# GpSimd splits the second layer's query input; tiles and small items dealt anew

**Profile.** How to read it: one execution, slowest core, us unless ns; L and a number is a source line. 1 busy time by engine, 2 the same in 40 slices (tenths; PEclk the granted TensorE clock), 3 DMA queues, 4 the chain that set the end, 5 groups by cost and what they waited for, 6 DMA issues and landing times.

```text
span 261.7 us, 6823 instructions; the slowest of 8 cores (258.3 to 261.7 us)
## 1 busy us (share of the span) xinstructions
PE 236.5 (90%) x2088; PEld 143.4 (55%) x2088; DVE 202.5 (77%) x386; ACT 166.7 (64%) x213; POOL 80.6 (31%) x83
## 2 busy tenths in 40 slices
PE   5699998899999999979879989979999999999884
PEld 5565675565555555646655555645645445555442
DVE  4577879678779899899777899899879889886033
ACT  2553339676777676488546757578767577568970
POOL 8290596585229970142201000052141000100100
PEclk9999999999999999999988999999999999999999
DMA  5795069400664800000202000000022001010001
GB/s 129 243 240 103 1 147 245 96 13 11 194 132 105 186 19 5 2 14 5 71 23 63 23 4 20 4 12 9 12 84 71 4 12 24 3 54 22 21 24 40
DMA packets 11193, 16.28 MB, mean 62 GB/s; under 512 B 4296, under 2 KB 7688, under 8 KB 11160
## 3 DMA queue, kind: packets, MB, share of 16 engines
q1 hardware_dynamic: 10092, 13.15, 20.2%
q0 software_dynamic: 624, 1.64, 2.0%
q10 hardware_dynamic: 444, 1.06, 1.2%
HBM read 4.79 MB, written 0.52 MB: 20 GB/s over the span
## 4 chain that ended last, share of the span: by engine, by line
PE 66%; issue 9%; DMA 9%; DVE 9%; ACT 4%; POOL 1%; DVEq 1%; ACTq 0%; POOLq 0%; SPq 0%
PE ring L696 21%; PE po L825 20%; PE ps L802 10%; DVE negmax L1073 6%; PE ps L637 4%; DMA late<-w_qkv 4%; DMA q_stack<-q_split_next 3%; PE ring L657 3%; PE ring L645 3%; ACT probs L1004 2%; DMA q_stack<-q_split 1%; PE ps L728 1%; PE ring L673 1%; PE ring L704 1%; DVE nm_parts L1054 1%
## 5 line engine op out<-in xcount | busy, mean ns | idle before, releaser
L1073 DVE TENSOR_REDUCE negmax<-ring 128x1 f32<-128x512 f32 x256 | 162.3, 683 | 22.5 <-PE ring L696 20.9
L1004 ACT ACTIVATE probs<-ps 128x1024 f32<-128x1024 f32 x128 | 128.3, 1024 | 47.9 <-PE ps L802 47.1
L696 PE MATMUL ring<-k_stack,q_stack 64*128 64x512 f32 x256 | 94.9, 466 | 9.7 <-DVE negmax L1073 4.6
L802 PE MATMUL ps<-q_stack,k_stack 64*128 64x256 f32 x512 | 81.6, 307 | 2.5 <-ACT probs L1004 1.8
L696 PEld LDWEIGHTS ring<-k_stack,q_stack 64*128 64x128 f32 x256 | 41.9, 185 | 55.2 <-issue 53.2
L802 PEld LDWEIGHTS ps<-q_stack,k_stack 64*128 64x128 f32 x512 | 57.2, 186 | 9.9 <-issue 8.3
L825 PE MATMUL po<-probs,vx 128*32 128x256 f32 x768 | 55.6, 392 | 0.9 <-ACT o_raw L970 0.8
L825 PEld LDWEIGHTS po<-probs,vx 128*32 128x32 f32 x768 | 18.8, 109 | 17.4 <-issue 6.5
L1351 POOL TENSOR_TENSOR attn<-attn,dens 128x256 f32<-128x256 f32 x5 | 3.7, 731 | 64.4 <-DMA dens<-dinv 64.4
L825 PE MATMUL po<-probs,k_split 128*32 128x256 f32 x256 | 18.6, 388 | 0.0
L1285 POOL TENSOR_TENSOR rstd<-var,mhalf 128x2 f32<-128x2 f32 x4 | 2.9, 714 | 45.0 <-DVE var L1033 45.0
(11 more groups left out here) (129 smaller groups left out, 216.5 us busy)
## 6 DMA issues: line engine op xcount, KB each, us to landing
k_stack<-k_split SPq DMA_DIRECT2D x12, 256.0 KB, 4.1
k_stack<-k_split_next SPq DMA_DIRECT2D x9, 256.0 KB, 4.7
q_stack<-q_split SPq DMA_DIRECT2D x9, 128.0 KB, 2.4
attn<-o_raw SPq DMA_DIRECT2D x15, 64.0 KB, 2.0
q_stack<-q_split_next POOLq DMA_DIRECT2D x3, 256.0 KB, 6.8
q_stack<-q_split POOLq DMA_DIRECT2D x6, 128.0 KB, 2.4
dens<-dinv SPq DMA_DIRECT2D x20, 32.0 KB
probs<-ctxT SPq DMA_DIRECT2D x1, 512.0 KB, 6.2
```

The lines of the kernel that those rows point to most:

```text
L696: mm = nc.tensor.matmul(dst, q_stack[lane, 2 * g + j, at:at + P], k_stack[l][lane, 2 * g + j, BANK * kh:BANK * kh + BANK], start=True, sto ...
L802: mm = nc.tensor.matmul(ps[:, s % 2, i, HQ * j:HQ * j + HQ], k_stack[l][lane, 2 * g + j, P * kb:P * kb + P], q_stack[lane, 2 * g + j, HQ * ...
L1004: nc.scalar.activation(probs[:, s % PROBS, :], ps[:, s % 2].rearrange("p i n -> p (i n)"), ACT.Exp, scale=SCALE).then_inc(probs_ready, 1)
L1073: nc.vector.tensor_reduce(negmax[:, G % 2, kh, col:col + 1], src, AX.X, ALU.max, negate=True).then_inc(vector_emptied, 1)
```

**Timings so far.**

| what | before |
|---|---|
| median of 3 runs | 263.59 us (263.06 to 265.01) |
| profiled execution | 263.48 us, span of the slowest core 261.7 us |
| spans of the 8 cores | 258.3 to 261.7 us |
| granted TensorE clock, mean of a core | 0.980 to 1.000 |
| TensorE busy | 236.5 us (90%) |
| VectorE busy | 202.5 us (77%), of it 162.3 us in 256 maxima |
| ScalarE busy | 166.7 us (64%) |
| GpSimd busy | 80.6 us (31%) |
| two value blocks of layer 1 on VectorE | 1.9 us (1.0 + 0.9) |
| filler matmuls on `ones`, eight in a row | 1.09 us |

**Task.**

```python
# layer 0                                   # x: 512x256, context: 1024x256, 16 heads of 16
Q, K, V = query @ Wq.T + bq, ctx @ Wk.T + bk, ctx @ Wv.T + bv
scores  = einsum('bhqd,bhkd->bhqk', Q, K) / sqrt(16)
context = einsum('bhqk,bhkd->bhqd', softmax(scores), V)
x = layernorm(context @ W_o.T + b_o + query) * gamma + beta
# layer 1
xn = layer_norm(x, ln_gamma, ln_beta)
q = xn @ bit_quant(Wq).T + bq               # bit_quant: clip(round(W / mean|W|), -1, 1) * mean|W|
k, v = ctx @ bit_quant(Wk).T + bk, ctx @ bit_quant(Wv).T + bv
out = einsum(softmax(q k^T / 4), v)
return x + (out @ bit_quant(Wo).T + bo)
```

**Modification.** The high and low halves of the second layer's input (`split_x1`) are made by GpSimd for both halves of the queries. The tables are dealt anew: how many maximum tiles stand in each step (`TILES_OF`), how many items of a step go before the values (`BEFORE_VALUES`), which items follow the step's tiles (`AFTER_TILES`), the steps of small items, and how many filler matmuls stand ahead of an item (`BUSY_BEFORE`, `WARMING`). `TO_VECTOR` lists items that VectorE instead of ScalarE takes out of PSUM: four `maxT` and one value block are added to it.

```diff
-WARMING = 8
+WARMING = 10
...
-BETWEEN = ((4, ('sq1',)), (4, ('sk', 1, 0)), (7, ('sk', 1, 1)), ...
+BETWEEN = ((4, ('sq1',)), (4, ('sk', 1, 1)), (7, ('sk', 1, 0)), ...
...
-BEFORE_VALUES = '02022222240222200202222202022222040232220212221202022222020122220202222202022222000222220202222202022222020222120202222202012222'
+BEFORE_VALUES = '22122222241222202212222222122222241222222211222222120222221122212212222222122222201220222212222222122222221222222212222222112222'
...
-BUSY_BEFORE = {('xnT', 1): 1, ('q1', 1): 2, ('sq0',): 1, ('max', 0, 0, 0, 1, 0): 4, ('q0', 0): 2, ('xnT', 0): 1, ('sk', 0, 1): 1}
+BUSY_BEFORE = {('xnT', 1): 1, ('q1', 1): 3, ('max', 0, 0, 0, 1, 0): 4, ('q0', 0): 2, ('xnT', 0): 1, ('sk', 0, 1): 1, ('sq1',): 1, ('k', 1, 0, 0): 1, ('maxT', 8): 1, ('maxT', 0): 1, ('v', 0, 0): 2}
...
-TILES_OF = ("04031222402314222311223224031223",
-            "22230132201412241324131133130424",
-            "14021122104320242212004123240341",
-            "31402224023313230410000000020000")
+TILES_OF = ("04031223411322222213221413140132",
+            "24230122311302241324131133130423",
+            "14030032102430242222004223240231",
+            "32402224023213230330000100100000")
-GAM_STEP = 5
-K1_STEPS = (10, 12, 16, 20)
+GAM_STEP = 7
+K1_STEPS = (11, 12, 16, 20)
...
-QUANT_STEPS = (0, 9, 27, 27)
+QUANT_STEPS = (3, 14, 27, 30)
...
-SPLIT_BY_POOL = set()
+SPLIT_BY_POOL = {('x1', 0), ('x1', 1)}
...
-AFTER_TILES = {('xnT', 0), ('o', 1, 1), ('k', 1, 0, 1), ('o', 2, 1), ('k', 1, 1, 0), ('xnT', 1), ('o', 2, 0), ('o', 0, 1), ('q1', 1), ('bo', 0)}
+AFTER_TILES = {('o', 0, 1), ('q1', 1), ('v', 0, 3), ('xnT', 1), ('k', 1, 0, 0), ('q1', 0), ('xnT', 0), ('o', 1, 1), ('o', 2, 1)}
...
-TO_VECTOR = {('v', 1, 1), ('v', 1, 3)}
+TO_VECTOR = {('v', 1, 1), ('maxT', 4), ('v', 1, 0), ('v', 1, 3), ('maxT', 2), ('maxT', 9), ('maxT', 15)}
```

More of the change, by code:

```diff
@@ L59 @@
 FIRST_TILES = 24
-BETWEEN = ((4, ('sq1',)), (4, ('sk', 1, 0)), (7, ('sk', 1, 1)), (8, ('k', 0, 1, 0)), (11, ('q0', 1)), (14, ('v', 0, 0)), (16, ('k', 0, 1, 1)), (17, ('maxT', 0)), (19, ('v', 0, 1)), (22, ('v', 0, 2)))
+BETWEEN = ((4, ('sq1',)), (4, ('sk', 1, 1)), (7, ('sk', 1, 0)), (8, ('k', 0, 1, 0)), (11, ('q0', 1)), (14, ('v', 0, 0)), (16, ('k', 0, 1, 1)), (17, ('maxT', 0)), (19, ('v', 0, 1)), (22, ('v', 0, 2)))
 V0_STEP = 5
-MAXT_LEAD = (3, 3, 3, 3, 3, 3, 5, 3, 4, 3, 3, 3, 3, 3, 3)
-AHEAD = '22211240222112222221122222211222222112102121122221211222402112222221122222201422222112222221122222211222202112322221101223211222'
+MAXT_LEAD = (3, 3, 3, 3, 3, 3, 5, 3, 4, 4, 3, 3, 3, 3, 3)
@@ L66 @@
+AHEAD = '22211240222112222221122222211222222112102121122221211222402112222221102222201442222112222221122222211222202110322221101223221222'
 FIRST = 2
-BEFORE_VALUES = '02022222240222200202222202022222040232220212221202022222020122220202222202022222000222220202222202022222020222120202222202012222'
-VALUES_TAKEN = '00020202020202020211111111111111110202020202020202020202020202020202020202021111112011111111111111111111111102020202020202020202'
-BUSY_BEFORE = {('xnT', 1): 1, ('q1', 1): 2, ('sq0',): 1, ('max', 0, 0, 0, 1, 0): 4, ('q0', 0): 2, ('xnT', 0): 1, ('sk', 0, 1): 1}
+BEFORE_VALUES = '22122222241222202212222222122222241222222211222222120222221122212212222222122222201220222212222222122222221222222212222222112222'
@@ L75 @@
+VALUES_TAKEN = '00020202020202020211102111111111111102020202020202020202020202020202020202022011112011111111111111111111111102020202020202020202'
+BUSY_BEFORE = {('xnT', 1): 1, ('q1', 1): 3, ('max', 0, 0, 0, 1, 0): 4, ('q0', 0): 2, ('xnT', 0): 1, ('sk', 0, 1): 1, ('sq1',): 1, ('k', 1, 0, 0): 1, ('maxT', 8): 1, ('maxT', 0): 1, ('v', 0, 0): 2}
 BUSY_PLACED = (0, 1, 0, 0, 0, 0, 0, 0, 0, 0, 0, 0, 0, 0, 0, 0)
-TILES_OF = ("04031222402314222311223224031223",
-            "22230132201412241324131133130424",
-            "14021122104320242212004123240341",
-            "31402224023313230410000000020000")
+TILES_OF = ("04031223411322222213221413140132",
+            "24230122311302241324131133130423",
+            "14030032102430242222004223240231",
+            "32402224023213230330000100100000")
@@ L82 @@
 ABS_STEPS = (1, 3, 4, 5)
-GAM_STEP = 5
-K1_STEPS = (10, 12, 16, 20)
+GAM_STEP = 7
+K1_STEPS = (11, 12, 16, 20)
 V1_STEPS = (51, 51, 51, 51)
-QUANT_STEPS = (0, 9, 27, 27)
-BO_STEPS = (16, 83)
-RES_STEP = 11
-ADD_STEPS = (27, 30, 83, 90)
+QUANT_STEPS = (3, 14, 27, 30)
+BO_STEPS = (14, 85)
+RES_STEP = 13
+ADD_STEPS = (29, 31, 85, 87)
 COMPACT = ((0, 0), (1, 0), (2, 0), (2, 1), (3, 0))
-COMPACT_SOON = (3, 4, 6)
-COMPACT_INVERT, COMPACT_SPREAD, COMPACT_DIVIDE = (5, 6, 13)
-INVERT_AFTER = {(0, 1): (3, 4, 5, 6), (1, 1): (4, 4, 5, 6), (3, 1): (-9, -4, -4, -4)}
@@ L97 @@
-DIVIDE_AFTER = {(0, 1): (6, 7), (1, 1): (6, 7), (3, 1): (-3, -1)}
+COMPACT_SOON = (6, 3, 3)
+COMPACT_INVERT, COMPACT_SPREAD, COMPACT_DIVIDE = (5, 6, 16)
+INVERT_AFTER = {(0, 1): (4, 5, 5, 6), (1, 1): (4, 4, 5, 6), (3, 1): (-9, -5, -5, -4)}
+DIVIDE_AFTER = {(0, 1): (6, 7), (1, 1): (6, 6), (3, 1): (-4, -3)}
 O_AFTER = (7, 7, 11)
 STATS, STANDARD = ((8, 13), (10, 14))
-TURN, SPLIT_X1, PROJECT_Q1, SPLIT_Q1, STACK_Q1 = (15, 16, 17, 18, 17)
-SPLIT_BY_POOL = set()
+TURN, SPLIT_X1, PROJECT_Q1, SPLIT_Q1, STACK_Q1 = (15, 16, 17, 18, 18)
```

**Effect.** The kernel now needs 2.3% more time.

| | before | after |
|---|---|---|
| median of 5 runs | 263.30 us | 269.08 us (268.82 to 270.76) |
| ratio to before | | 1.0227, 95% interval 1.0179 to 1.0274 |
| profiled execution | 263.48 us | 268.93 us |
| spans of the cores in it | 258.3 to 261.7 us | 261.5 to 267.2 us |
| cores with a mean granted clock of 0.998 or more, mean span over the timed runs | 259.4 us (41 cores of 19 runs) | 262.4 us (4 cores of 5 runs) |

The kernel became 5.8 us slower. The last line parts the loss: cores that hardly ever ran at the low clock lost 3.0 us, and the rest goes with the clock of the slowest core, whose mean over the runs was 0.988 before and 0.970 after.

A forecast was written before the change was run, and what follows sets the result against it. TensorE was taken as the bound. Taking back 2 us of the 4.6 us of waits and the turn's hole together, less some 1 us for fillers and the later split, gave 1 us faster: 262.6 us, between 259.6 and 265.8.

The forecast's parts named there:

- tiles dealt anew and freed VectorE time: Turn into the second layer: these may fill TensorE's idle hole; 2 us taken back from it and the 4.6 us of waits together.
- VectorE relieved, part of 4.6 us of waits back: TensorE's twelve waits ending on a VectorE maximum, 4.6 us: all that a lighter VectorE can give back directly.
- its sum would hardly change: VectorE loses 2.2 us of splitting, gets four transposed maxima (1.4 us) and a value block (about 1 us), away from the turns.
- The hole of 1.65 us at the turn into the second layer, and 1.6 us at the low clock behind it, filled in part: From 132 us TensorE idles 1.65 us of four, then runs four at clock 0.59, losing about 1.6 us; may be filled.
- The split 0.8 us later in each turn: Both turns between layers: GpSimd takes 0.61 + 1.29 us per pair, so the split ends 0.8 us later in each.
- Six more filler matmuls, up to 0.8 us: On TensorE: six more fillers, net of the one dropped, at about 0.14 us each, cost up to 0.8 us.
- The strongest way to slower: Both turns: 0.8 us falls through the queries' chain into the hole, 1.6 us, as much again at low clock: 266.5 us.

**Why the prediction was wrong.**

The forecast was 1 us faster, 262.6 us within 259.6 to 265.8; the kernel took 269.08 us, 5.8 us slower.

**The main cause is the new dealing of the first 45 steps.** With these steps alone put back as before, the changed kernel took 263.74 us, the time of the kernel before (ratio 1.0002, 0.9968 to 1.0035); with these steps alone changed, the kernel before took 267.52 us (ratio 1.0145, 1.0084 to 1.0205). Alone they bring 3.9 of the 5.8 us: 0.8 us at full clock needs one more number of the change, as the next point shows. The step of the forecast that failed is the one that took back 2 us from "tiles dealt anew and freed VectorE time": it counted the new tables as a gain, from no row, and looked only at the turn between the layers. On cores at full clock steps 8 to 45 became 2.6 us longer, where the forecast had no cost at all.

- *Steps 25 to 45, 0.8 of the 2.6 us: shown.* At step 29 VectorE's subtraction of 128x8 elements, between the maxima and their transposition, took 1.22 us instead of 0.16, because GpSimd ran a two-input subtraction at the time; TensorE waited 1.2 us for it. With GpSimd's division alone three steps earlier, as before the change, the subtraction took 0.16 us and these steps 32.0 us instead of 32.9; the kernel took 268.13 us, a gain that is not clear of the noise. The collision needed both the early dealing and that number: with only the early steps changed it did not come, and with only them put back neither.
- *Steps 8 to 25, 1.8 us: shown to come from the early dealing, its parts only read from the trace.* At full clock TensorE's idle time in these steps grew by 1.0 us (0.9 to 1.9) and its busy time by 0.9 us; of its matmuls there only two are new, a filler of 0.5 us. The trace has the following waits of TensorE there, on a core at full clock of the changed kernel:

```profile
PE ring L645 <- ACT full L901: 0.6, 1, 0.6
PE ring L704 <- ACT full L901: 0.5, 1, 0.5
PE ring L763 <- issue: 0.3, 1, 0.3
```

  Before, these steps had two waits:

```profile
PE ring L696 <- DVE negmax L1073: 0.3, 1, 0.3
PE ring L704 <- issue: 0.2, 1, 0.2
```

  The two for ScalarE stand behind projections of the second layer's keys: there are three ring banks, and the item three places on waits until ScalarE has emptied the projection's bank. The first (0.6 us) is the projection of the neighbouring step. The second (0.5 us) is a `maxT` three places behind the projection of step 20; before, a value block stood between the two and filled that time. Moving the first projection one step earlier, together with the scale that it needs, did not mend it (270.18 us): a new wait of 1.3 us arose for that scale. What each of these waits costs stays open.
- *The clock, the rest: seen in the profiles, not tested alone.* Low clock came at new places, behind such idle time. On one core of the changed kernel TensorE was busy 2.81 of the 4 us in which it waited at step 29, and in the next 4 us the granted clock was 0.57 of 2.4 GHz, so mostly at the lower of its two levels, 1.2 GHz:

```profile
88.00:92.00 4.00, 2.81 (x29) 1.44 (x28) 3.75 (x8) 1.41 (x2) 3.68 (x3) 1.00 0.93 202
92.00:96.00 4.00, 4.00 (x33) 2.08 (x29) 2.57 (x5) 2.20 (x3) 3.44 (x4) 0.57 0.07 17
```

  Idle time alone does not bring it: all eight cores of the changed kernel waited 1.2 us at step 29, and this one alone fell there. In the profiles of three kernels with the new early dealing (the change, the change without its fillers, the kernel before with the early dealing alone), seven of 24 cores went to the low clock between 46 and 113 us, all between 52 and 56 or between 90 and 93 us. In those of three kernels without it (before, with the split alone, the change with the early steps put back), none of 24 did between 46 and 113 us; in the changed kernel with GpSimd's division put back it was none of eight, and with the first projection of the keys and its scale put back two of eight, at 47.6 and at 93.8 us; the latter was the only core of that run on which the collision of step 29 came and TensorE waited 1.2 us. The time is that of the slowest core, so such a loss counts in full when it meets one: the slowest core was 2.3 us above the cores at full clock before (261.7 and 259.4 us) and 5.3 us after (267.8 and 262.4), means over the runs. One thing stays open: in the profiled execution of the changed kernel the slowest core, and one other, had their low clock at 195 us, in the second turn, where no other kernel's profile has any; why is not known.

The other terms, in the order of the forecast:

- *VectorE relieved, part of 4.6 us of waits back: no.* The waits for its maxima are 4.7 us after. That its sum would hardly change was right (202.5 to 203.4 us), though VectorE took 0.41 us for a turned maximum where 0.35 was the most allowed.
- *The hole of 1.65 us at the turn into the second layer, and 1.6 us at the low clock behind it, filled in part: no.* At full clock the first turn's steps became 0.3 us longer. The loss by the clock was that of one core of eight in the kernel before; another was idle as long there (1.59 us of four) and kept a clock of 1.00.
- *The split 0.8 us later in each turn: right in size at full clock, too small in what it brings.* TensorE waited 0.7 us for it in the first turn with the split alone, and the two turns' stretches became 0.5 and 0.4 us longer. Yet the split alone cost 2.0 us (265.60 us, ratio 1.0080): more cores fell to the low clock in the turn, seven of eight against four in one execution of each. In the whole change this cost does not show: with the early steps put back the kernel contains the split and takes no longer than before, so something in the later tables gives as much back. One part of it stands in the traces. At step 77 the kernel before has the same collision as at step 29, on all eight cores, and so it has with the split alone:

```profile
172.89 0.59 DVE L1054 TENSOR_TENSOR nm_parts<-nm,nm_parts 128x8 fp32r<-128x8 f32 x1
173.63 0.38 PE L704 MATMUL ring<-cols,nm_parts 128*8 128x128 f32 x2 [0.88 <-DVE nm_parts L1054]
```

  With the later tables it is gone, here in the changed kernel:

```profile
177.12 0.16 DVE L1054 TENSOR_TENSOR nm_parts<-nm,nm_parts 128x8 fp32r<-128x8 f32 x1
177.43 0.38 PE L704 MATMUL ring<-cols,nm_parts 128*8 128x128 f32 x2 [0.32 <-DVE nm_parts L1054]
```

  Steps 56 to 84 took 48.2 us with the split alone and 47.2 with the split and the later tables. Also, two cores of eight instead of seven fell to the low clock between 113 and 140 us. What each is worth in the time was not tried.
- *Six more filler matmuls, up to 0.8 us: counted at half.* Each count of the tables is two matmuls in the trace, which has 58 fillers instead of 42; 12 of the 16 new ones stand ahead of items, 1.6 us at the 0.14 us of the forecast. Putting all fillers back brought 0.9 us (268.20 us, ratio 1.0150, 1.0087 to 1.0214), so the size comes near 0.8 by luck, and it is not clear of the noise.
- *The strongest way to slower, 266.5 us by the split with the low clock behind it:* it came true for the split alone, in a smaller size (265.60 us), but not in the whole change, where the early tables made the loss.

**What to carry to other kernels.**

A change of a schedule's tables is a change in every step that they touch, whatever the headline of the change is: compare the starts of all steps, not the stretch around the operation that was moved. An operation of GpSimd that reads two tensors is best kept away in time from small two-input operations of VectorE that others wait for; moving any other item of GpSimd's queue can push it onto one. Where the slowest core sets the time, a loss can cost about twice what it is at full clock: the early dealing alone made steps 8 to 45 longer by 1.8 us on cores at full clock, and the time by 3.9 us.

**What the runs showed of the hardware.**

VectorE's subtraction with two inputs in SBUF waits for a GpSimd operation with two inputs that already runs, and ends with it: 1.22 us from 89.41 us, to 90.63, where GpSimd's ended at 90.61. In the eight profiled kernels, on all cores, 129 of these 128x8 subtractions began 17 ns or more behind the start of such an operation of GpSimd, with 0.26 us or more of it left, and each ended 21 to 32 ns behind its end, 0.29 to 1.27 us long instead of 0.16. The kernel before has such collisions too (0.98 us at 114.3 us on one core). 16 of them began inside a GpSimd tensor-scalar operation and took 0.16 us all the same, and VectorE's maxima, from PSUM, keep their 0.69 us.

A few nanoseconds decide. In the changed kernel with the first projection of the keys one step earlier, the two operations of step 29 began almost at once. On seven cores the subtraction began between 8 ns ahead of GpSimd's operation and 3 ns behind it, and took 0.16 us; on the eighth it began 17 ns behind and took 1.27 us. One of the seven, then the eighth:

```profile
90.94 0.16 DVE L1054 TENSOR_TENSOR nm_parts<-nm,nm_parts 128x8 fp32r<-128x8 f32 x1
90.94 1.29 POOL L1246 TENSOR_TENSOR late<-late 128x512 f32<-128x512 f32 x1
...
91.49 1.26 POOL L1246 TENSOR_TENSOR late<-late 128x512 f32<-128x512 f32 x1
91.51 1.27 DVE L1054 TENSOR_TENSOR nm_parts<-nm,nm_parts 128x8 fp32r<-128x8 f32 x1
```

The Trainium skill, "SBUF — State Buffer", section "Who interferes with whom", says that a VectorE instruction with two SBUF inputs contends with a GpSimd instruction that reads SBUF, that the port pair the two engines share is an exclusive lock, and that the order of issue decides who blocks. The 129 cases and the seven agree with the lock and the order and, for two-input operations of GpSimd, with the first statement. The 16 cases began when the tensor-scalar operation, which reads SBUF too, still had 0.43 to 0.52 of its 1.57 us to run, and were not held; there the measurement decides, for that last third alone, as none began earlier in one.
